# Splitting the emptying of two-bank PSUM units between ScalarE and VectorE in a fused attention and ternary FFN layer

**Trace summary.** One profiled execution on the slowest core, in us unless ns is written; L12 is line 12 of the kernel. 1 busy time (PEld: TensorE's weight loads), 2 busy tenths in 40 slices (PEclk: granted clock), 3 DMA queues, 4 the chain that ended last, 5 costly groups with the idle time before them and its releaser, 6 DMA issues.

```text
span 759.2 us, 11498 instructions; the slowest of 8 cores (753.8 to 759.2 us)
## 1 busy us (share of the span) xinstructions
PE 691.8 (91%) x4050; PEld 335.8 (44%) x4050; DVE 417.8 (55%) x623; ACT 243.4 (32%) x322; POOL 99.1 (13%) x131
## 2 busy tenths in 40 slices
PE   2777888877789888999999999999999999999998
PEld 1344544544445444444444444444444444444443
DVE  6667564678577566276556435351554554401653
ACT  3456666657557443222333333333100000000000
POOL 3112222224122211000000001010010000000000
PEclk9999999999999999999999999999999999999999
DMA  7974464766848624659786614533353676200883
GB/s 155 204 161 103 87 122 92 171 146 194 216 143 261 201 69 128 171 198 303 216 281 175 213 56 131 200 114 110 111 200 133 206 223 195 98 1 20 244 232 115
DMA packets 65415, 121.49 MB, mean 160 GB/s; under 512 B 22096, under 2 KB 28112, under 8 KB 65360
## 3 DMA queue, kind: packets, MB, share of 16 engines
q1 hardware_dynamic: 46752, 64.46, 28.0%
q0 software_dynamic: 18608, 56.30, 27.2%
HBM read 103.30 MB, written 16.78 MB: 158 GB/s over the span
## 4 chain that ended last, share of the span: by engine, by line
PE 81%; ACT 6%; DMA 5%; issue 4%; DVE 2%; POOL 2%; SPq 0%; ACTq 0%; DVEq 0%; POOLq 0%
PE pST L1199 8%; PE pY L1221 7%; PE pSS L1199 7%; PE pST L1221 7%; PE pW L1199 7%; PE pW L1221 7%; PE pSS L1221 7%; PE pY L1199 7%; PE pSS L977 4%; PE pW L1134 4%; PE pW L977 4%; PE pSS L1134 3%; ACT Am L922 3%; DMA xr<-x 2%; PE pSS L966 2%
## 5 line engine op out<-in xcount | busy, mean ns | idle before, releaser
L1221 PE MATMUL pY<-w2t,hT 128*128 128x512 bf16 x256 | 66.0, 379 | 0.1
L1221 PE MATMUL pST<-w2t,hT 128*128 128x512 bf16 x256 | 66.0, 379 | 0.0
L1221 PE MATMUL pSS<-w2t,hT 128*128 128x512 bf16 x256 | 66.0, 379 | 0.0
L1221 PE MATMUL pW<-w2t,hT 128*128 128x512 bf16 x256 | 66.0, 379 | 0.0
L524 POOL TENSOR_SCALAR_AFFINE_SELECT Am<-Am 128x1024 bf16<-128x1024 bf16 x32 | 35.3, 1104 | 208.4 <-ACT Am L922 208.4
L1199 PE MATMUL pST<-xnT,w1t 128*128 128x512 bf16 x272 | 61.5, 379 | 0.0
L1199 PE MATMUL pSS<-xnT,w1t 128*128 128x512 bf16 x256 | 57.9, 379 | 0.4 <-DVE consts L705 0.4
L1199 PE MATMUL pW<-xnT,w1t 128*128 128x512 bf16 x256 | 57.9, 379 | 0.0
L1199 PE MATMUL pY<-xnT,w1t 128*128 128x512 bf16 x240 | 54.2, 379 | 0.0
L719 DVE TENSOR_SCALAR w1t<-stg,consts 128x2048 bf16<-128x2048 f32 (+1 forms) x18 | 21.0, 1165 | 54.1 <-PE pY L1199 53.9
L517 POOL DMA_DIRECT2D stg<-w1r x32 | 25.1, 784 | 163.3 <-DVE w1t L722 147.5
(11 more groups left out here) (185 smaller groups left out, 1043.0 us busy)
## 6 DMA issues: line engine op xcount, KB each, us to landing
stg<-w1r POOLq DMA_DIRECT2D x32, 1024.0 KB, 7.5
stg<-w2r SPq DMA_DIRECT2D x16, 1024.0 KB, 9.0
stg<-w2r POOLq DMA_DIRECT2D x16, 1024.0 KB, 7.1
xr<-x SPq DMA_DIRECT2D x16, 512.0 KB, 5.2
res_scr<-rst SPq DMA_DIRECT2D x16, 512.0 KB, 3.2
res<-res_scr SPq DMA_DIRECT2D x32, 256.0 KB, 3.6
xs<-x SPq DMA_DIRECT2D x32, 256.0 KB, 3.9
out<-osb SPq DMA_DIRECT2D x32, 256.0 KB, 2.5
```

Of the source, the lines that this page charges most:

```text
L1221: return e.matmul(out_bank(n), hT[:, j, 128 * t:128 * t + 128], w2t[8 * dh + j // 4][:, j % 4, :], start=(j == 0), stop=(j == NJ - 1))
```

**Starting point.**

- time, median of 3 runs: 759.47 us (757.98 to 760.49)
- the profiled execution's own time: 760.95 us
- its span on the slowest core (the eight: 753.8 to 759.2): 759.2 us
- TensorE matmul busy: 691.8 us, 91%
- VectorE busy: 417.8 us, 55%
- ScalarE busy: 243.4 us, 32%
- GpSimd busy: 99.1 us, 13%
- mean granted clock of each core: 0.990 to 0.993
- chain that ended last: TensorE, ScalarE, DMA, VectorE: 81%, 6%, 5%, 2%

**Computes.**

```python
# per batch entry, x is [2048, 1024]
xn = layernorm(x)
# 16 heads, 16 features for q and k, 64 for v
q, k, v = xn @ Wq.T, xn @ Wk.T, xn @ Wv.T
qf, kf = taylor_exp(q), taylor_exp(k)       # [1, x/2, (x outer x)/(4*sqrt 2)]
y = tril(qf @ kf.T) @ v                     # causal, not normalised
y = y * rsqrt(mean(y*y) + 1e-5) * g_weight  # per head
attn = y @ Wo.T
# ternary(w): clip(round(w / mean|w|), -1, 1), for both FFN weights
ffn = gelu(xn @ ternary(W1).T + b1) @ ternary(W2).T + b2
out = x + attn + ffn
```

**Modification.** The two kinds of unit that held two unlike things are each emptied by two engines. Of a `vk` unit ScalarE copies the values alone, 512 columns where it copied 1024, and VectorE copies the 512 columns of key products; this applies to tiles 0 to 14 and 28 to 30. Of a `qv` unit ScalarE makes the two squares as before and VectorE copies the values; there are three of these, in slots 6, 10 and 14. A unit of these kinds counts as emptied when both engines have counted it. In VectorE's list the copy of the key products stands behind the RMS scaling of the tile before and ahead of the masking of the state, and the copy of the values behind the sum of squares of the slot. The key features, which VectorE makes from the key products, wait for VectorE's copy in place of ScalarE's.

```diff
--- before.py
+++ after.py
@@ -29,8 +29,9 @@
-EMPTIED_BY = {"q": "D", "k": "D", "qk": "D", "qg": "A", "qv": "A", "s": "A",
-              "vk": "A", "v": "A", "kx": "A", "q2": "A", "vv": "A", "v1": "A", "t": "A",
+
+EMPTIED_BY = {"q": "D", "k": "D", "qk": "D", "qg": "A", "qv": "AD", "s": "A",
+              "vk": "AD", "v": "A", "kx": "A", "q2": "A", "vv": "A", "v1": "A", "t": "A",
               "wo": "D", "th": "D"}
@@ -125,8 +126,8 @@
 A_DONE = []
 D_DONE = []
 for _kind, _n in UNITS:
-    A_DONE.append((A_DONE[-1] if A_DONE else 0) + (EMPTIED_BY[_kind] == "A"))
-    D_DONE.append((D_DONE[-1] if D_DONE else 0) + (EMPTIED_BY[_kind] == "D"))
+    A_DONE.append((A_DONE[-1] if A_DONE else 0) + ("A" in EMPTIED_BY[_kind]))
+    D_DONE.append((D_DONE[-1] if D_DONE else 0) + ("D" in EMPTIED_BY[_kind]))
 
 
 PAIR_NO = [(n - UID[("s", 31)]) % 2 for n in range(len(UNITS))]
@@ -331,9 +332,9 @@
         e.wait_ge(pWU, UID[key] + 1)
 
     def unit_emptied(e, key):
-        if EMPTIED_BY[key[0]] == "A":
+        if "A" in EMPTIED_BY[key[0]]:
             e.wait_ge(aW, A_DONE[UID[key]])
-        else:
+        if "D" in EMPTIED_BY[key[0]]:
             e.wait_ge(dW, D_DONE[UID[key]])
 
     def bank_free(e, key):
@@ -641,9 +642,25 @@
             e.tensor_copy(qkT[:, B % 2, :, :].rearrange("p a t -> p (a t)"),
                           banks(("qk", B))).then_inc(dW, 1)
 
+        def empty_kx(n):
+
+            key = own_unit(n)
+            if key[0] == "vk":
+                unit_filled(e, key)
+                e.tensor_copy(vk[:, n % 2, 512:1024], bank(key, 1)).then_inc(dW, 1)
+
+        def empty_v(B):
+
+            unit_filled(e, ("qv", B))
+            e.tensor_copy(values(side_value(B)), bank(("qv", B), 1)).then_inc(dW, 1)
+
         def features_k(i):
             b = i % 2
-            unit_emptied(e, own_unit(i))
+            key = own_unit(i)
+            if key[0] == "vk":
+                e.wait_ge(dW, D_DONE[UID[key]])
+            else:
+                unit_emptied(e, key)
             kx = vk[:, b, 512:1024].rearrange("p (h f) -> p h f", h=8, f=64)
             k16 = kx[:, :, 0:16]
             p0 = list(k16.ap[0])
@@ -756,11 +773,14 @@
             if i in LN_LATE:
                 ln_b(LN_LATE[i])
             if i == 0:
+                empty_kx(0)
                 features_k(0)
             if ln_tile(i) is not None:
                 ln_a(ln_tile(i))
             if i >= 1:
                 rms_and_scale(i - 1)
+            if i + 1 < NI:
+                empty_kx(i + 1)
             if i % 16 < 15:
                 e.wait_ge(pU, updates(i))
                 e.tensor_tensor(
@@ -780,6 +800,8 @@
                 empty_wo(i - 3)
             if side_unit(i) is not None and side_unit(i)[0] == "qk":
                 empty_qk(B + 1)
+            if side_unit(i) is not None and side_unit(i)[0] == "qv":
+                empty_v(B + 1)
             if i in A1_SLOT and A1_SLOT.index(i) in A1_DVE:
                 n = A1_SLOT.index(i)
                 abs_sum(("a1", n), C_A1 + n)
@@ -860,9 +882,7 @@
         def empty_own(n):
             key = own_unit(n)
             unit_filled(e, key)
-            if key[0] == "vk":
-                ins = e.copy(vk[:, n % 2, :], banks(key))
-            elif key[0] == "v":
+            if key[0] in ("vk", "v"):
                 ins = e.copy(vk[:, n % 2, 0:512], bank(key))
             else:
                 ins = e.copy(vk[:, n % 2, 512:1024], bank(key))
@@ -890,8 +910,6 @@
                 e.activation(qf1[0:32, n % 2, 0, :], bank(key)[0:32, :], AF.Square)
                 ins = e.activation(qf1[32:64, n % 2, 1, :], bank(key)[32:64, :],
                                    AF.Square)
-                if kind == "qv":
-                    ins = e.copy(values(side_value(n)), bank(key, 1))
             ins.then_inc(aW, 1)
 
         def rms_sqrt(i):
```

**Effect.** The edit hardly moved the run time (-0.43%).

The kernel with the change takes 757.08 us (median), against 760.04 us for the kernel before in the same rounds: a ratio of 0.9957, 95% interval 0.9946 to 0.9967. It is 3.0 us faster, by 0.43%. (Executions in which one die ran slower are left out of the ratios here but are counted in the medians, so the two can differ a little.) The profiled execution took 755.65 us, with cores of 748.6 to 753.9 us.

What follows compares the result with a forecast made beforehand. In the attention TensorE was taken to be short of free banks, up to slot 31. The terms 2.3 + 1.8 + 1.3 - 1.5 gave 3.9 us, taken as 3: 756.5 us predicted, range 752.8 to 760.2.

Steps and rivals of the forecast that it cites:

- The vk units: Attention, 55 to 180 us: half of TensorE's 4.7 us of waits for ScalarE's 1024-column copies would go, gaining 2.3 us.
- the halving: Only half of the 4.7 us of waits counted, since VectorE's copy stands behind the RMS scaling: 2.3 us.
- The three qv units: Units holding values to copy, in slots 6, 10 and 14: each loses 0.59 us on the chain, gaining 1.8 us.
- The last three vk units: Tiles 28 to 30: each copy of 1.02 us stands on the chain and gives 0.43 us, gaining 1.3 us.
- The first slots: Slots 0 to 4: VectorE carries the chain through the normalisation, and its added copies cost about 1.5 us.
- its first term: The gain of 2.3 us, half of TensorE's 4.7 us of waits for `vk` copies between 55 and 180 us.
- The cut from 3.9 to 3: Whole sum: some gain meets other waits, such as ScalarE's squares of scores and loads for the mean of |W1|.
- the late term: Tiles 28 to 30: three `vk` copies on the chain give 0.43 us each, gaining 1.3 us.
- the qv term: Three `qv` units: ScalarE's value copies, 0.59 us each on the chain, gaining 1.8 us.
- The strongest rival: VectorE late at key products, 18 units free 0.3 us later: 5.1 us more, 764.6 us; chance of slower 0.12.

**Why the prediction was right, and where its terms were not.**

The kernel went from 760.04 to 757.08 us, 3.0 us or 0.43% (interval 0.33 to 0.54%). The forecast was a gain of 3 us out of a sum of 3.9, and "faster" at 0.54. The direction and the main cause were as forecast: in the first half of the attention TensorE waits for PSUM banks to be emptied, and two engines that empty a unit at once free it sooner. In the ten slots 5 to 15 the kernel takes 83.04 us where it took 87.02. That this is the bank and not the time taken off ScalarE was shown by giving ScalarE that time back with tiny copies behind the point where it counts a unit as emptied: the kernel stayed 0.37% faster than before (interval 0.18 to 0.56%), and slots 5 to 15 kept 3.2 of their 4.0 us. The size per unit fits: VectorE's copy of 690 ns ends last where ScalarE's of 1012 ns did, a `vk` unit is empty 0.30 us sooner, and with the key products alone moved the slots that empty one are 0.24 to 0.37 us shorter.

Term by term:

- **The vk units, forecast 2.3 us.** With the key products alone moved, slots 5 to 15 are 2.6 us shorter. I had taken half of TensorE's waits for ScalarE's copy, because VectorE's copy stands behind the RMS scaling. That was read from one slot, the one of tile 7, and that slot is an exception. At tiles 4 and 7 VectorE ends only 0.1 us sooner than ScalarE's copy of both banks did; at tile 6 and at tiles 8 to 14 the scaling is done before the unit is full, both engines start together and the unit is empty 0.30 us sooner, on all eight cores. Size right, a little low; the halving stood for a delay that is not there in most slots, and what keeps the gain down is that VectorE's 0.69 us is the longer of the two copies.
- **The three qv units, forecast 1.8 us.** With these alone moved, three slots are shorter by 0.46 to 0.49 us each, 1.4 together. The forecast was the whole 0.59 us of ScalarE's copy; VectorE's copy (0.69 us) and the second of the two squares, which ends last in its place, keep the rest. Here the cause is mostly ScalarE's list and not the bank: in the kernel with ScalarE's time given back 1.2 of the 1.4 us were gone, and the squares of the next scores stand directly behind in ScalarE's list.
- **The last three vk units, forecast 1.3 us.** They gave 0.1 us (35.07 to 34.97 us from slot 27 to slot 31). This is the step that failed: I took each 1.02 us copy on the chain as worth its 0.43. At tiles 28 and 29 TensorE's wait behind the copy fell from 0.8 to 0.5 us each (at tile 29 the view names a DMA for it before), since VectorE's 0.69 us and not ScalarE's 0.59 us ends last. At tile 30 VectorE came out of a ternary step 1.91 us long, had the scaling still ahead, and its copy began only at 272.31 us where the bank was full at about 271.5: TensorE waited 1.27 us, before 0.78, and that took nearly all of it back.
- **The first slots, forecast a cost of 1.5 us.** Slots 0 to 3 are 2.3 us longer and slots 3 to 5 win back 0.8, so the net of 1.5 was right in size. (The forecast counted the `vk` waits from 55 us on; by that count the 0.8 belongs to its first term, and the cost here was 2.3.) The reason was only half right: I had VectorE carry the chain and pay its added copies. What it pays for is order. The copies of tiles 1, 3 and 5 stand behind the statistics of a tile to be normalised, and TensorE waits 1.1 us, 2.7 us and 0.8 or 2.2 us for them; only the one at tile 3 shows as a longer slot. With tile 3's copy (and tile 29's) given back to ScalarE, slots 0 to 3 were 1.6 us shorter. That kernel took 754.74 us, ratio 0.9935 (0.9907 to 0.9962), and its interval overlaps that of the change.
- **Left out of the sum: the clock behind slot 15.** From slot 15 to 16 the mean fell from 6.77 to 5.84 us. Before, seven of the eight cores had a stretch of lower clock between 155 and 175 us, after, three of eight. Whether the change did that is open: it was one core with the query units alone and five with the key products alone.

These sizes are 2.6 + 1.4 + 0.1 - 1.5 = 2.6 us, and 0.9 at slot 15 makes 3.5; the mean start of slot 31 moved by 3.8 and the median time by 3.0. The cut from 3.9 to 3 was put down to other waits, such as those for the loads of W1. No such loss was seen on average (slots 16 to 18 took 11.22 and 11.25 us); the cut happened to stand in for the late term that failed. So the total came out as forecast in part by luck: the late term failed by 1.2 us and the qv term by 0.4, the clock gave 0.9 that nobody had counted, and the cut of 0.9 covered the rest. One profile of each kernel can't settle a few tenths in these slots, since the cores of one profile differ there by 0.6 us.

The strongest rival, VectorE late in slots 10 to 15 behind its 2.28 us sums of |W1|, did not come about: the slots from 10 to 15 are all shorter, slot 13 by the least (0.15 us), and VectorE's copy started there as soon as the unit was full. It did come about elsewhere, at tiles 1, 3, 5 and 30.

The Trainium skill's page "PSUM — Partial Sum Buffer", section "Specifications (TRN2)", says that ScalarE and VectorE can read PSUM in parallel at full bandwidth as long as they don't meet in a bank. The trace agrees: with VectorE in the other bank at the same time, ScalarE's 512 columns took 586 ns; in the kernel before, where VectorE had no part in such a unit, they took 584.

**What to carry to other kernels.**

Where the producer waits for a unit of several banks, let a second engine empty one of them: what it is worth is the time by which the later of the two engines is done sooner (here 0.30 us a unit), not the time taken off the first (0.43 us). Each engine works in order, so look at what stands ahead of the new copy in every stage, and not in one slot: a copy of 0.69 us cost 2.7 us of waiting where a normalisation stood ahead, and nothing where the engine was idle. Where a copy would come late, leave that unit to the engine that is free.

**What was unexpected of the hardware.**

Whether TensorE's clock falls behind slot 15 differs from core to core in one execution of one kernel. Where it falls, the eight matmuls of a value tile take up to 3.52 us, and 1.89 where it does not: before, core 5, and after, core 4, both directly behind the wait for the mask of `Am` of about 1.8 us.

```profile
167.88 0.39 PE L1100 MATMUL pY<-vk,Am 128*128 128x64 bf16 x8 [1.75 <-POOL Am L524]
168.33 3.52 PE L977 MATMUL pW<-wv_sb,xnT 128*128 128x512 bf16 x8
```

```profile
164.52 0.39 PE L1118 MATMUL pY<-vk,Am 128*128 128x64 bf16 x8 [1.77 <-POOL Am L525]
165.00 1.89 PE L995 MATMUL pW<-wv_sb,xnT 128*128 128x512 bf16 x8
```

The granted clock there was 0.56 of full speed, near the lower level of 1.2 GHz, in the first case (168.0 to 171.6 us) and 1.00 in the second (165.0 to 166.8 us). TensorE had also waited 1.04 us for the `qv` unit some 2 us earlier in the first case, and 0.55 in the second. But the count of cores with a lower clock there was 1 of 8 with the query units alone, 5 with the key products alone, 5 with ScalarE's time given back and 7 with tiles 3 and 29 given back, which has the lowest median of all; so the fewer cores after the change can't be put down to it from these runs.
